# Routed rows added in memory by accumulating indirect transfers onto one row per token that starts as the shared expert's output

**Trace summary.** How to read it: one execution, slowest core, us unless ns; L and a number is a source line. 1 busy time by engine, 2 the same in 40 slices (tenths; PEclk the granted TensorE clock), 3 DMA queues, 4 the chain that set the end, 5 groups by cost and what they waited for, 6 DMA issues and landing times.

```text
span 660.2 us, 11306 instructions
## 1 busy us (share of the span) xinstructions
PE 521.9 (79%) x3472; PEld 407.3 (62%) x3473; DVE 324.5 (49%) x746; ACT 229.9 (35%) x372; POOL 247.6 (38%) x414
## 2 busy tenths in 40 slices
PE   4535969798778888799979998069999999999700
PEld 3224646566455555565555655059999999999700
DVE  5325636564445545353685455024444444444346
ACT  7201526363435444357414342023333323333100
POOL 7620021423050503223107777703433434434454
PEclk9855879797879788889989999579999999999955
DMA  5999292949495969802191112257768677776283
GB/s 149 135 111 195 75 96 48 86 61 122 78 109 95 118 102 97 110 18 81 34 333 53 49 52 89 76 202 267 256 250 297 251 283 266 265 285 245 92 269 120
DMA packets 82202, 97.74 MB, mean 148 GB/s; under 512 B 17559, under 2 KB 63934, under 8 KB 82046
## 3 DMA queue, kind: packets, MB, share of 16 engines
q1 hardware_dynamic: 74782, 81.59, 55.4%
q0 software_dynamic: 4480, 9.25, 4.3%
q10 hardware_dynamic: 2912, 6.56, 3.0%
HBM read 21.98 MB, written 16.40 MB: 58 GB/s over the span
## 4 chain that ended last, share of the span: by engine, by line
PE 47%; SPq 13%; DMA 13%; POOL 11%; DVE 7%; issue 6%; ACT 2%; ACTq 1%; DVEq 0%; POOLq 0%
PE ps_b L1709 10%; POOL rows_sorted L637 10%; PE ps_mx L1681 9%; PE ps_s L1681 8%; PE ps_o L1463 5%; SPq L393 5%; DMA QS<-m_lo 5%; DMA KS<-h2T 5%; SPq L432 4%; SPq L412 3%; PE ps_s L1444 3%; PE ps_mx L1415 2%; PE ps_o L1673 1%; DVE y_in L269 1%; DVE y_in L273 1%
## 5 line engine op out<-in xcount | busy, mean ns | idle before, releaser
L658 POOL DMA_INDIRECT results<-x_all x76 | 72.9, 959 | 126.3 <-DVE x_all L1114 114.7
L729 DVE TENSOR_REDUCE mx<-ps_mx 128x4 f32<-128x1024 f32 x60 | 73.3, 1221 | 83.2 <-PE ps_mx L1415 83.0
L1186 ACT ACTIVATE probs<-ps_s 128x1024 f32<-128x1024 f32 x64 | 65.5, 1024 | 112.7 <-PE ps_s L1444 112.6
L1415 PE MATMUL ps_mx<-KS,QS 96*128 96x256 f32 x240 | 53.5, 353 | 46.0 <-DMA KS<-split_k_lo 35.7
L1334 ACT ACTIVATE act_g<-ps_mx 128x512 f32<-128x512 f32 x76 | 45.5, 598 | 113.4 <-PE ps_mx L1681 112.6
L1108 DVE TENSOR_TENSOR hid<-act_g,ps_s 128x512 f32<-128x512 f32 x76 | 52.2, 687 | 64.0 <-PE ps_s L1681 64.0
L1463 PE MATMUL ps_o<-probs,V 128*32 128x256 f32 x512 | 77.9, 429 | 0.0
L637 POOL DMA_INDIRECT rows_sorted<-x_all,pos x64 | 64.6, 1009 | 34.8 <-issue 18.6
L1415 PEld LDWEIGHTS ps_mx<-KS,QS 96*128 96x128 f32 x240 | 39.3, 226 | 61.6 <-issue 45.9
L1709 PE MATMUL ps_b<-w_down,hid 128*128 x608 | 74.2, 275 | 0.9 <-DVE x_all L1114 0.9
L1681 PE MATMUL ps_mx<-rowsT,h2T 128*128 128x256 f32 x456 | 71.2, 292 | 2.2 <-DVE rowsT L1101 2.1
(11 more groups left out here) (250 smaller groups left out, 710.2 us busy)
## 6 DMA issues: line engine op xcount, KB each, us to landing
h2T<-w_gate SPq DMA_DIRECT2D x38, 512.0 KB, 3.0
h2T<-w_up SPq DMA_DIRECT2D x38, 512.0 KB, 3.9
x_all<-rows_sorted SPq DMA_DIRECT2D x38, 130.0 KB, 2.2
rows_sorted<-pad_row SPq DMA_DIRECT2D x4, 1216.0 KB, 16.1
y_in<-results SPq DMA_DIRECT2D x4, 1024.0 KB, 9.9
QS<-split_q_hi SPq DMA_DIRECT2D x24, 128.0 KB, 4.1
KS<-split_k_hi SPq DMA_DIRECT2D x24, 128.0 KB, 5.1
QS<-split_q_lo SPq DMA_DIRECT2D x24, 128.0 KB, 6.2
```

The lines of the kernel that those rows point to most:

```text
L658: pool.indirect_dma_start(results, bass.IndirectOffsetOnAxis(ap=rows_in[k][:, m, ID_COL:ID_COL + 1].bitcast(U32), axis=0), y_rows[k][:, m, ...
L729: dve.tensor_reduce(mx[h][:, c // 2, 4 * (c % 2):4 * (c % 2) + 4], bank, AX.X, ALU.max)\
L1186: act.activation(probs[c % 2][:, :, :, :], ps_s[:, :, :, :], ACT.Exp).then_inc(s["exp_done"], 1)
L1415: last = pe.matmul(bank[:, k, :], QS[p.par][0:M_ROW, hd, q0:q0 + P], KS[p.par][0:M_ROW, hd, h * S:h * S + S], start=True, stop=True)
```

**Old kernel.**

| what | value |
|---|---|
| time, median of 3 | 669.37 us |
| span of the profiled execution | 660.2 us |
| TensorE busy, 460 to 580 us (middle of the groups) | 120.0 of 120.0 us, granted clock 1.00 |
| TensorE busy, 620 to 640 us | 3.82 of 20 us |
| GpSimd busy, 500 to 540 us | 15.34 of 40 us |
| DMA engines' share, 500 to 540 us | 0.75 |
| last scatter to `rows_sorted` | issued 426.94 us |
| first and last store to `results` | begun 447.6 and 627.4 us |

**Computes.**

```python
h = _layernorm(x) * (1 + cb) + sb
logits = h_flat @ router_w.T                      # 4096 tokens, 7 experts
top_vals, top_idx = jax.lax.top_k(logits, 2)
top_w = softmax(top_vals)
combine = sum(one_hot(top_idx, 7) * top_w[..., None], axis=1)
routed_out = _swiglu(h_flat, w_gate, w_up, w_down)         # hidden 512
mixed = einsum('end,ne->nd', routed_out, combine)
mixed = mixed + mean(_swiglu(h_flat, sw_gate, sw_up, sw_down), axis=0)
x = x + gb * mixed                                # gb: one row per batch entry
```

**Change tried.**

`results` (two places for each token) becomes `ffn_sum` (one row for each token, and rows for the padding). The shared expert's blocks are copied out of PSUM by VectorE, and SyncE writes them to `ffn_sum`. The routed stores are issued with `compute_op=ALU.add`, and the first of them waits until all eight blocks are in place. The stores of a group wait until those of the group before it have landed. The end loads 512 bytes for each token where it loaded 1,024, and VectorE alone multiplies by `gb` and adds to `x2`, two operations for each of the eight blocks where there were three.

```diff
@@ -55,7 +54,8 @@
     x_in = x_tok.rearrange("(s g p) d -> s p g d", s=2, p=P)
     x_res = x_tok.rearrange("(g m r) d -> m g (r d)", g=B, m=P, r=2)
     rows_sorted = nc.dram_tensor("rows_sorted", [GROUPS * GROUP, ROW], F32, kind="Internal").ap()
-    results = nc.dram_tensor("results", [PLACES + GROUPS * GROUP, D], F32, kind="Internal").ap()
+    ffn_sum = nc.dram_tensor("ffn_sum", [TOKENS + GROUPS * GROUP, D], F32, kind="Internal").ap()
+    sum_rows = ffn_sum[0:TOKENS, :].rearrange("(g m r) d -> m g (r d)", g=B, m=P, r=2)
     gate_rows = nc.dram_tensor("gate_rows", [B, D], F32, kind="Internal").ap()
     out_v = out.rearrange("b s d -> (b s) d").rearrange("(g m r) d -> m g (r d)", g=B, m=P, r=2)
 
@@ -252,28 +253,12 @@
         def set_columns(eng, k, h):
 
             n = TILES // 2
-            eng.tensor_copy(row_tiles(h)[:, :, :, ID_COL].bitcast(I32),
-                            ids[:, k, :].rearrange("p (i h t) -> p h i t", h=2, t=n)[:, h]).then_inc(s["cols_set"], 1)
+            if k == 0:
+                eng.tensor_copy(row_tiles(h)[:, :, :, ID_COL].bitcast(I32),
+                                ids[:, :].rearrange("p (i h t) -> p h i t", h=2, t=n)[:, h]).then_inc(s["cols_set"], 1)
             eng.tensor_copy(row_tiles(h)[:, :, :, W_COL],
                             top_w[k][:, :].rearrange("p (i h t) -> p h i t", h=2, t=n)[:, h]).then_inc(s["cols_set"], 1)
 
-
-        FINAL_POOL = (1, 3, 5)
-        FINAL_DVE = tuple(g for g in range(PAIRS) if g not in FINAL_POOL)
-        FINAL_ORDER = (0, 2, 1, 4, 3, 6, 5, 7)
-
-        def collect(eng, g, n, who):
-
-            eng.wait_ge(y_loaded[g // 2], DMA)
-            sums = y_in[:, g, :, 0:D]
-            eng.tensor_tensor(sums, sums, y_in[:, g, :, D:2 * D], ALU.add).then_inc(s["f_sum_" + who], 1)
-            eng.wait_ge(s["f_sum_" + who], n + 1)
-            gb2 = gb_bc[:, 2 * g:2 * g + 2, :].rearrange("p q (u d) -> p q u d", u=1).broadcast_to([P, 2, 2, D])
-            sums4 = sums.rearrange("p (q r) d -> p q r d", q=2)
-            eng.tensor_tensor(sums4, sums4, gb2, ALU.mult).then_inc(s["f_gated_" + who], 1)
-            eng.wait_ge(s["f_gated_" + who], n + 1)
-            rows = x2[:, 2 * g:2 * g + 2, :].rearrange("p q (r d) -> p (q r) d", r=2)
-            eng.tensor_tensor(rows, rows, sums, ALU.add).then_inc(s["f_out_" + who], 1)
 
         def row_tile(n):
             i, k = n // TILES, n % TILES
@@ -450,6 +435,16 @@
             keep_h2(Pair(3, 0))
             keep_h2(Pair(3, 1))
 
+            def base(g, par):
+
+                sp.wait_ge(s["s_kept"], g + 2)
+                sp.dma_start(sum_rows[:, bass.ds(g * 2, 2), :], shared_y[par][:, :, :].rearrange("p (q r) d -> p q (r d)", q=2))\
+                  .then_inc(y_based[par], DMA)
+            base(0, 0)
+            with sp.Fori(1, PAIRS // 2) as t:
+                base(t * 2 - 1, 1)
+                base(t * 2, 0)
+
             def load_rows(j, k):
                 sp.dma_start(rows_in[k], rows_sorted[bass.ds(j * GROUP, GROUP), :].rearrange("(m p) d -> p m d", p=P))\
                   .then_inc(rows_loaded[k], DMA)
@@ -499,6 +494,7 @@
             for k in range(2):
                 load_rows(k, k)
             load_weights(1)
+            base(PAIRS - 1, 1)
             for k in range(2, RING):
                 load_rows(k, k)
             SP_TURNS = (GROUPS - ROWS_AHEAD) // RING
@@ -512,15 +508,12 @@
 
             for k in range(RING):
                 sp.wait_ge(y_stored[k], GROUP_TILES * DMA * len(range(k, GROUPS, RING)))
-            places = results[0:PLACES, :].rearrange("(g k m z) d -> g m k (z d)", g=PAIRS // 2, k=2 * TILES, z=TOP)
 
             for g in range(PAIRS // 2):
-                sp.dma_start(y_in[:, 2 * g:2 * g + 2, :, :].rearrange("p i k d -> p (i k) d"), places[g]).then_inc(y_loaded[g], DMA)
-            for g in FINAL_ORDER:
-                if g in FINAL_POOL:
-                    sp.wait_ge(s["f_out_p"], FINAL_POOL.index(g) + 1)
-                else:
-                    sp.wait_ge(s["f_out_v"], FINAL_DVE.index(g) + 1)
+                sp.dma_start(y_in[:, 2 * g:2 * g + 2, :, :].rearrange("p i (q r) d -> p (i q) (r d)", q=2),
+                             sum_rows[:, 4 * g:4 * g + 4, :]).then_inc(y_loaded[g], DMA)
+            for g in range(PAIRS):
+                sp.wait_ge(s["f_out"], g + 1)
                 sp.dma_start(out_v[:, 2 * g:2 * g + 2, :], x2[:, 2 * g:2 * g + 2, :]).then_inc(s["out_done"], DMA)
             sp.wait_ge(s["out_done"], DMA * PAIRS)
 
@@ -581,14 +574,13 @@
                                pattern=[[1, EXPERTS], [-1, EXPERTS]], channel_multiplier=0).then_inc(s["consts2"], 1)
             pool.affine_select(out=before[:, :], in_=before[:, :], compare_op=ALU.is_gt, fill=0.0, base=0,
                                pattern=[[1, P]], channel_multiplier=-1).then_inc(s["consts2"], 1)
-            for k in range(TOP):
-                pool.iota(ids[:, k, :], pattern=[[TOP * P, TOK_TILES]], base=k, channel_multiplier=TOP).then_inc(s["consts2"], 1)
+            pool.iota(ids[:, :], pattern=[[2 * P, TOK_TILES // 2], [1, 2]], base=0, channel_multiplier=2).then_inc(s["consts2"], 1)
             pool.iota(group_lo[:, :, :], pattern=[[GROUP, GROUPS], [0, EXPERTS]], base=0, channel_multiplier=0,
                       allow_small_or_imprecise_dtypes=True).then_inc(s["consts2"], 1)
-            pool.wait_ge(s["consts2"], 9)
+            pool.wait_ge(s["consts2"], 8)
 
             pool.memset(pad_row[:, :], 0.0).then_inc(s["pads_set"], 1)
-            pool.iota(pad_columns[:, :, ID_COL - D].bitcast(I32), pattern=[[P, GROUPS * GROUP_TILES]], base=PLACES, channel_multiplier=1)\
+            pool.iota(pad_columns[:, :, ID_COL - D].bitcast(I32), pattern=[[P, GROUPS * GROUP_TILES]], base=TOKENS, channel_multiplier=1)\
                 .then_inc(s["pads_set"], 1)
 
             def normalise2(p):
@@ -647,24 +639,29 @@
 
                 pool.wait_ge(s[f"scattered0{h}"], DMA * TOK_TILES // 2)
                 set_columns(pool, 1, h)
-                pool.wait_ge(s["cols_set"], 2 * h + 6)
+                pool.wait_ge(s["cols_set"], h + 5)
                 scatter(1, h)
 
             def store(t, k):
                 weighed = number(pool, GROUP_TILES * (t * RING + k + 1) + 1)
+                landed = number(pool, GROUP_TILES * DMA * (t + (k > 0)))
                 pool.wait_ge(s["pads_set"], 1)
                 pool.wait_ge(s["y_done2"], weighed)
+                if not (isinstance(t, int) and t * RING + k == 0):
+
+                    pool.wait_ge(y_stored[(k - 1) % RING], landed)
                 for m in range(GROUP_TILES):
-                    pool.indirect_dma_start(results, bass.IndirectOffsetOnAxis(ap=rows_in[k][:, m, ID_COL:ID_COL + 1].bitcast(U32), axis=0),
-                                            y_rows[k][:, m, :], None).then_inc(y_stored[k], DMA)
-            with pool.Fori(0, GROUPS // RING) as t:
+                    pool.indirect_dma_start(ffn_sum, bass.IndirectOffsetOnAxis(ap=rows_in[k][:, m, ID_COL:ID_COL + 1].bitcast(U32), axis=0),
+                                            y_rows[k][:, m, :], None, compute_op=ALU.add).then_inc(y_stored[k], DMA)
+            pool.wait_ge(y_based[0], DMA * (PAIRS // 2))
+            pool.wait_ge(y_based[1], DMA * (PAIRS // 2 + 1))
+            for k in range(RING):
+                store(0, k)
+            with pool.Fori(1, GROUPS // RING) as t:
                 for k in range(RING):
                     store(t, k)
             for j in range(GROUPS // RING * RING, GROUPS):
                 store(j // RING, j % RING)
-            for n, g in enumerate(FINAL_POOL):
-                collect(pool, g, n, "p")
-
         @block.vector
         def _(dve):
 
@@ -928,18 +925,13 @@
                 dve.tensor_tensor(hid_s[par][:, c, :], act_g[c % 2][:, :], s_up_ps[c % 2], ALU.mult)\
                    .then_inc(s["s_hid"], 1)
 
-            def shared_add(g, par):
+            def shared_keep(g, par):
                 dve.wait_ge(s["s_down_done"], g + 1)
                 if not (isinstance(g, int) and g == 0):
-                    dve.wait_ge(s["s_added"], g)
-                else:
-                    dve.wait_ge(s["s_gated"], 1)
-                gb2 = gb_bc[:, bass.ds(g * 2, 2), :].rearrange("p q (u d) -> p q u d", u=1).broadcast_to([P, 2, 2, D])
-                dve.tensor_tensor(gated[:, :, :].rearrange("p (q r) d -> p q r d", q=2),
-                                  ps_s[:, par, :, :].rearrange("p a (r d) -> p a r d", r=2), gb2, ALU.mult).then_inc(s["s_gated"], 1)
-                dve.wait_ge(s["s_gated"], g + 2)
-                rows = x2[:, bass.ds(g * 2, 2), :].rearrange("p q d -> p (q d)")
-                dve.tensor_tensor(rows, rows, gated[:, :, :].rearrange("p t d -> p (t d)"), ALU.add).then_inc(s["s_added"], 1)
+
+                    dve.wait_ge(y_based[par], DMA * ((g + 1) // 2) if isinstance(g, int) else (g + par) * (DMA // 2))
```

(53 more changed lines are left out.)

**After the run.** Slower: a run takes 9.2% more time than it did.

The changed kernel takes 730.95 us (median of 4, 729.52 to 733.84) against 668.95 us before. The ratio is 1.092, with a 95% interval of 1.089 to 1.096: 62 us slower.

What follows compares the result with a forecast made beforehand. The prediction took TensorE, 4.89 us a group, to bound the groups, with stores and the new wait hidden. Only the end changed: +1.5 - 2 - 7.5, 8 us less than 669, so 661 us, range 655 to 697.

Steps and rivals of the forecast that it cites:

- Where the groups were bound: In the groups: TensorE has no pause, 4.89 us a group; GpSimd issues two stores, then waits 2.66 us for VectorE.
- Down 1.1 us before the next group's rows are weighed: In the groups: second store begins 1.27 us after the first, lands 2.5 us later, so the new wait is harmless.
- It adds 0.3 to 0.8 us: In the groups: estimate for the addition reading its destination in memory, still hidden by the 1.1 us.
- The way to the other side: Groups' stores: landing or issue over 1.1 us later; at 2 us, 38 groups lose 0.9 each, 695 us; slower 0.30.
- The shared expert's copies and transfers cost nothing: Shared blocks' copies out of PSUM and their transfers run while scatters set the pace, so they cost nothing.
- The end of the kernel: After the groups: store's landing, load and VectorE remain; +1.5 - 2 - 7.5, so 8 us less.
- 0.5 in the sum for the landing: At the end: the addition may add 0.5 us to the last landing of 2.23 us.
- 2 in the sum: At the end: the first load brings half the bytes, so 2 us come off its 6.17 us.
- 7.5 in the sum: At the end: VectorE alone, 16 operations at 0.73 us, needs 11.7 us instead of 19.2, 7.5 less.
- the sum left it as it was: At the end: the last output transfer of about 5 us stays.
- The 1 us for the last group's wait: At the end: the last group's stores wait for those of the group before, about 1 us more.

**Why the prediction was wrong.**

The prediction said 661 us and faster, with 655 to 697 as its range. The kernel took 730.95 us against 668.95.

The main cause is a loop that the change closes: GpSimd may begin the stores of a group only when those of the group before have landed, and an adding store is slow to issue and to land. One turn is 0.30 + 1.55 us from the first store to the second, 4.4 us until it lands and 0.77 us to the next start, 7.0 us, with 6.87 us measured as the mean of 37 turns. TensorE needs 4.89 us for a group. Without the wait, and with each token's second choice in a row of its own, as many additions ran at TensorE's pace and the kernel took 659.96 us.

- **Where the groups were bound** was read rightly for the kernel before: TensorE without a pause, stores off the path with 2.66 us of GpSimd's time idle in each group.
- **"Down 1.1 us before the next group's rows are weighed"** is the step that failed. It took the median landing of 2.5 us for the second store of a group. In the trace of before the median mixes first stores at 2.2 to 2.5 us with second ones that go out beside 1 MB of weights and mostly land in 3.1 to 3.4 us. It also left out what lies between a landing and the next start: 0.77 us. The 1.1 us are the distance to the start of the next store (569.69 us), and not to its rows being weighed. In the kernel before VectorE had weighed the next rows at 568.92 us; the second store before them began at 566.06 us and landed 3.3 us later, at 569.36 us, so already there it was not down when the rows were ready. So even plain stores need 1.27 + 3.3 + 0.77 = 5.3 us for a turn and not 3.8. With plain stores and the wait the kernel took 691.21 us; with neither the addition nor the wait, 657.62 us. With plain stores, the wait and weights' transfers cut to 1/32, where stores land in 2.3 us, it took 653.95 us, so the premise of the step held only without that traffic.
- **"It adds 0.3 to 0.8 us"** for the addition was too small. Beside the weights' traffic it adds 0.4 us to a landing (4.4 against 4.0 us, both with the wait), and without other traffic 1.0 us (3.2 against 2.2 us at the end of the kernel). To each issue it adds 0.59 us (1.55 against 0.96), which the sum had no term for. So in the loop it is 1.0 us for each turn. Where nothing waited for a landing, both were hidden: 2.3 us in all. In the loop they come in every group: the kernel with additions and the wait takes 40 us more than the one with plain stores and the wait. With the weights' transfers cut, additions landed in 3.3 us and the loop took 5.97 us, and the kernel 697.35 us.
- **The way to the other side**, that each group waits for the store before it, was named, with its condition, a landing or an issue over 1.1 us later than a plain one, and a price of 0.9 us for each group. The condition came about: against the landing of 2.5 us that the sum started from, the second store was down 2.5 us later (0.58 us by the first one's issue, 1.9 us by its own landing). But the price was too low: it took 2 us for this and again left out the 0.77 us. The real excess was 2.04 us in each of 37 turns, 75.5 us, and not 34.
- **The shared expert's copies and transfers cost nothing**: no run shows a cost. With neither addition nor wait the kernel took 657.62 us, 11 us below the kernel before, where the end alone gained 14 in that trace. A cost of 3 us would be within what executions differ by.
- **The end of the kernel** gained 12.3 us, by the two traces, where the prediction had 8. From the last group's first store on, issue and landing are 0.6 and 1.0 us longer (0.5 in the sum for the landing), the load 2.1 us shorter (2 in the sum) and VectorE's part 9.5 us (7.5 in the sum): its operations followed each other every 0.60 us and not every 0.73. Not all of this needs the addition in memory: in the kernel before, VectorE and GpSimd share 24 operations of this size in 19.2 us, most of them 1.6 to 1.8 us long, and VectorE alone at 0.60 to 0.73 us for each would need 14.4 to 17.5 us by an estimate from these times. No run tried that. The time from its last operation to the end of the span fell from 5.1 to 2.8 us, where the sum left it as it was; no run tells why. The 1 us for the last group's wait was of no account: its first store began 12.4 us after VectorE's last rows (694.55 to 706.90), for the loop was two groups behind, and that is part of the 75.5 us.

The order itself can't be dropped while two transfers may add to one row. The Trainium skill, in "DMA: Bandwidth & Descriptors", section "Rules for kernel authors", says that an accumulating transfer reads its destination and writes it later with nothing to hold the bytes in between, and that the second is to wait for the earlier one's semaphore; no run here shows a sum that was lost for want of it. The Trainium skill, in "DMA: Bandwidth & Descriptors", section "Issuing engines are not separate DMA queues", says that transfers of all issuing engines run on the same 16 DMA engines and interleave. The traces agree: GpSimd's second store landed in 4.0 us beside SyncE's weights and in 2.3 us with those cut to 1/32.

**What to carry to other kernels.**

A new wait from a transfer's landing to the next transfer closes a loop. Its length is to be summed whole (issues, landing, the time from landing to the next start) and held against the work that the loop must keep up with; buffers don't shorten it. The landing is to be read for the very transfer that is in the loop and at its moment, not as the median of the line, as its neighbours may go out at a quieter time. Letting a transfer do the addition saved one VectorE operation in three and half of the last load, worth 12 us with VectorE left alone, but an order that is needed for each of 38 groups cost six times that.

**What the runs showed of the hardware.**

- An adding indirect store of 128 rows of 512 bytes kept GpSimd 1.55 us and landed in 3.2 us without other traffic; a plain one took 0.96 and 2.2 us. It made 144 packets where the plain one made 32, with the same bytes.
- A plain store beside two transfers of 512 KB landed in 3.1 to 3.4 us when it began from 0.1 us before to 0.5 us after the first of them, and in 3.8 to 4.0 us when it began 0.55 to 0.96 us after it, with three exceptions of 4.2 to 5.8 us.
- With additions and no wait, the DMA engines' busy share in the groups rose from 0.75 to 0.95, and TensorE's feed did not suffer.
- From the landing that GpSimd waited for to the start of its next indirect store it took 0.77 us, as it did from VectorE's last weighed rows to the store in the kernel before (568.92 to 569.69), where SyncE began its next load 0.06 us after the landing it waited for (711.96 to 712.02).
- A VectorE operation on 128 x 512 values took 1.63 us while GpSimd worked on such operations too, and 0.69 us alone. The Trainium skill, "SBUF — State Buffer", section "Who interferes with whom", says that a VectorE instruction with two inputs in SBUF contends with a GpSimd instruction that reads SBUF, and that whichever issues first has the shared port pair for its whole instruction. The trace fits this: VectorE's first operation, begun at 635.87 us just before GpSimd's at 635.92, took 0.69 us, and its next, begun while GpSimd's ran, 1.63 us. No run has these GpSimd operations alone.
